# The shared expert's gate: Silu replaced by tanh on ScalarE and two VectorE operations

**Trace summary.** One profiled execution on the slowest core, in us unless ns is written; L12 is line 12 of the kernel. 1 busy time (PEld: TensorE's weight loads), 2 busy tenths in 40 slices (PEclk: granted clock), 3 DMA queues, 4 the chain that ended last, 5 costly groups with the idle time before them and its releaser, 6 DMA issues.

```text
span 1373.6 us, 25369 instructions
## 1 busy us (share of the span) xinstructions
PE 1294.1 (94%) x6528; PEld 881.8 (64%) x6528; DVE 943.5 (69%) x2301; ACT 698.8 (51%) x1187; POOL 743.9 (54%) x787
## 2 busy tenths in 40 slices
PE   6996999589999999999999999999999999989997
PEld 5785888256666666666666666666666666656664
DVE  6884777556766677677667766776677767656655
ACT  4554555155545555555455555554555455544452
POOL 1433222256665555655566566655655566657773
PEclk9998999699999999999999999999999999999999
DMA  5886222333323332332233333323323332334442
GB/s 184 265 242 194 65 77 63 86 83 96 88 83 100 99 96 90 103 99 88 81 99 101 97 97 95 96 89 98 99 81 97 99 100 86 99 98 133 160 153 94
DMA packets 109482, 149.59 MB, mean 109 GB/s; under 512 B 18912, under 2 KB 56928, under 8 KB 108192
## 3 DMA queue, kind: packets, MB, share of 16 engines
q1 hardware_dynamic: 109344, 148.00, 35.8%
HBM read 109.40 MB, written 38.14 MB: 107 GB/s over the span
## 4 chain that ended last, share of the span: by engine, by line
PE 65%; DVE 4%; issue 4%; ACT 4%; DMA 2%; SPq 1%; POOL 1%; DVEq 0%; ACTq 0%; POOLq 0%
PE expert_gu L1483 8%; PE expert_gu L84 6%; PE expert_gu L86 5%; PE expert_gu L85 5%; PE y_ps L1559 5%; PE score_ps L1540 5%; PE low_ps L84 4%; PE low_ps L86 4%; PE low_ps L85 4%; PE expert_out L84 4%; PE expert_out L86 4%; PE expert_out L85 4%; PE max_ps L1525 3%; PE y_ps L1525 2%; DMA piece_raw<-r_scr 1%
## 5 line engine op out<-in xcount | busy, mean ns | idle before, releaser
L1439 POOL TENSOR_TENSOR h<-h,scalar_rep 128x512 f32<-128x512 f32 (+1 forms) x128 | 165.4, 1292 | 366.1 <-DVE h L1198 308.1
L1306 ACT ACTIVATE prob<-score_ps 128x512 f32<-128x512 f32 x256 | 152.9, 597 | 335.0 <-PE score_ps L1540 333.1
L1130 DVE CUSTOM_DVE_ANT_0 max_ps<-max_ps,causal_bf 128x384 f32<-128x384 f32 (+3 forms) x357 | 169.6, 475 | 116.3 <-PE max_ps L1525 114.5
L84 PE MATMUL expert_gu<-x_hi,expert_w 128*128 128x512 f32 x384 | 187.3, 488 | 2.7 <-issue 2.7
L1382 POOL TENSOR_TENSOR eh_lo<-h,eh_hi 128x512 fp32r<-128x512 f32 (+1 forms) x128 | 161.4, 1282 | 16.4 <-ACT eh_hi L1255 13.3
L86 PE MATMUL expert_gu<-x_hi,expert_w 128*128 128x512 f32 x384 | 152.1, 396 | 0.0
L85 PE MATMUL expert_gu<-x_lo,expert_w 128*128 128x512 f32 x384 | 151.9, 396 | 0.0
L1540 PE MATMUL score_ps<-q_stack,k_stack 99*128 99x512 bf16 (+3 forms) x512 | 124.2, 303 | 7.2 <-ACT prob L1309 2.7
L1525 PE MATMUL max_ps<-k_stack,q_stack 96*128 96x384 bf16 (+3 forms) x357 | 108.8, 305 | 14.3 <-DVE row_max L1130 12.8
L84 PE MATMUL expert_out<-eh_hi,expert_w 128*128 128x512 f32 x256 | 111.6, 436 | 8.0 <-DVE eh_lo L1089 7.3
L1525 PEld LDWEIGHTS max_ps<-k_stack,q_stack 96*128 96x128 bf16 x357 | 34.7, 97 | 121.9 <-DVE row_max L1130 62.7
(11 more groups left out here) (209 smaller groups left out, 3194.0 us busy)
## 6 DMA issues: line engine op xcount, KB each, us to landing
soft_rep<-sw_scr SPq DMA_DIRECT2D x128, 128.0 KB
scalar_rep<-sw_scr SPq DMA_DIRECT2D x64, 256.0 KB, 3.5
qk_scr<-qk_split SPq DMA_DIRECT2D x64, 192.0 KB, 3.1
v_scr<-v_tok SPq DMA_DIRECT2D x8, 1024.0 KB, 4.0
v_stack<-v_scr SPq DMA_DIRECT2D x32, 256.0 KB, 3.2
y_scr<-low SPq DMA_DIRECT2D x32, 256.0 KB, 2.1
q_stack<-qk_scr SPq DMA_DIRECT2D x64, 96.0 KB
k_stack<-qk_scr SPq DMA_DIRECT2D x64, 96.0 KB
```

What stands on the lines that cost most here:

```text
L84: nc.tensor.matmul(out, w_hi, x_hi, start=start, stop=False)
L1130: nc.vector.tensor_tensor_reduce(out=bank[:, 0:wd], in0=bank[:, 0:wd], in1=g["causal_bf"][:, TT - wd:TT], scale=1.0, scalar=NEG, op0=ALU.a ...
L1306: nc.scalar.activation(o, s_ps[:], ACT.Exp, scale=SCALE).then_inc(exped, 1)
L1439: nc.gpsimd.tensor_tensor(h[c][rows], h[c][rows], srep[rows], ALU.mult).then_inc(scaled, 1)
```

**Old kernel.**

| what | value |
|---|---|
| time, median of 3 (lowest to highest) | 1374.2 us (1373.99 to 1377.9) |
| profiled execution, its own time | 1375.37 us |
| its span | 1373.6 us |
| busy: TensorE, VectorE, ScalarE, GpSimd | 94%, 69%, 51%, 54% |
| L621 (Silu), count and mean | 24, 599 ns |
| L574 (gate times up), count and mean | 24, 684 ns |

**Computes.**

```python
sh = jax.nn.silu(hidden_states @ sh_gate_W.T) * (hidden_states @ sh_up_W.T) @ sh_down_W.T
return y + sh
```

**Change tried.** ScalarE computes tanh(gate/2) where it computed Silu(gate). VectorE then computes (tanh + 1) x gate in one operation, and, once that is written, multiplies by 0.5 and by up in a second one. This gives the same product, since silu(g) = 0.5 g (1 + tanh(g/2)). A semaphore, opened, orders the two.

```diff
@@ -444,8 +444,8 @@
         out_ps = psum("out_ps", [P, KC, TT], F32)
         w_rounded, w_split = sem("sh_w_rounded"), sem("sh_w_split")
         y_in = [sem(f"sh_y_in{s}") for s in range(2)]
-        gate_up, gated, product, h_rounded, h_ready, summed, added = map(
-            sem, "sh_gate_up sh_gated sh_product sh_rounded sh_ready sh_summed sh_added".split())
+        gate_up, gated, opened, product, h_rounded, h_ready, summed, added = map(
+            sem, "sh_gate_up sh_gated sh_opened sh_product sh_rounded sh_ready sh_summed sh_added".split())
         W1 = lambda c, m: slice((m * KC + c) * P, (m * KC + c + 1) * P)
         W2 = lambda i, m: slice(SG + i * C + m * P, SG + i * C + (m + 1) * P)
 
@@ -571,7 +571,9 @@
                 def gate(t, s, j):
                     dve.wait_ge(gated, 3 * t + j + 1)
                     slot = slot_of(s, j)
-                    nc.vector.tensor_tensor(sg[slot][:], sg[slot][:], gu[slot][1][:], ALU.mult).then_inc(product, 1)
+                    nc.vector.scalar_tensor_tensor(sg[slot][:], sg[slot][:], 1.0, gu[slot][0][:], ALU.add, ALU.mult).then_inc(opened, 1)
+                    dve.wait_ge(opened, 3 * t + j + 1)
+                    nc.vector.scalar_tensor_tensor(sg[slot][:], sg[slot][:], 0.5, gu[slot][1][:], ALU.mult, ALU.mult).then_inc(product, 1)
 
                 def loaded(t, s):
 
@@ -618,7 +620,7 @@
                     slot = slot_of(s, j)
                     act.wait_ge(gate_up, 3 * t + j + 1)
                     reached(act, h_ready, 3 * t + j - 1)
-                    nc.scalar.activation(sg[slot][:], gu[slot][0][:], ACT.Silu).then_inc(gated, 1)
+                    nc.scalar.activation(sg[slot][:], gu[slot][0][:], ACT.Tanh, scale=0.5).then_inc(gated, 1)
 
                 def round_h(t, s, j):
                     act.wait_ge(product, 3 * t + j + 1)
```

**Outcome.** The edit hardly moved the run time (+0.44%).

| | before | after |
|---|---|---|
| time, median of 18 (lowest to highest) | 1375.76 us (1372.71 to 1378.79) | 1381.24 us (1378.1 to 1387.08) |
| profiled execution, its own time | 1375.37 us | 1378.10 us |
| its span | 1373.6 us | 1376.4 us |
| TensorE's first instruction of the shared expert | 122.05 us | 121.98 us |
| TensorE's first instruction of the experts' stage | 253.19 us | 256.80 us |

The ratio of the times is 1.0044, interval 1.0033 to 1.0054: the change makes the kernel slower by 4.5 to 7.4 us (the interval times 1375.76 us). The profiled execution of after is the quickest of its 18. It lies only 2.7 us above the profiled one of before, so the two traces are compared stretch by stretch and not by their ends.

What follows compares the result with a forecast made beforehand. TensorE, full at 16.00 of 16 us, was to be held by the ring through VectorE's sum: 7 x 0.8 = 5.6 us, less 0.4 in the first tile, 5.2 us slower. Forecast 1379.6 us, range 1376.5 to 1387.

Steps and rivals of the forecast that it cites:

- the main cause: Shared expert, VectorE: two extra operations ahead of the sum into y, 1.44 us, 0.8 us more than the slack.
- The ring: Shared expert: down, turned weights, soft_lo, next sum, down again; the delay repeats, 14.02 us becoming 15.46 against a 14.66 period.
- the rival that the prediction named: VectorE's chain: earlier exponential closes pauses, addition hides in 2.12 us idle, ending at 1374 us; within 0.3% 0.25, faster 0.03.
- the slack: Between the end of VectorE's sum into y (177.71) and TensorE's next down (178.35): 0.64 us.
- The table reloads: ScalarE, shared expert: removing two 1.28 us reloads per tile alone gives almost nothing, perhaps 0.4 us in the first tile.
- less 0.4 in the first: First tile, where TensorE waits for the routing and the exponential comes late: a gain of 0.4 us.
- the seven sums that the prediction had counted: Shared expert: seven tiles have a sum into y that delays the next down, 7 x 0.8 = 5.6 us.
- L524 in every tile: VectorE's L524 beside GpSimd's subtraction, 1.43 us in the first tile; if in each tile, up to 1 us per tile more.
- The stage behind should shift whole: Stage after the shared expert: begins after it and should shift whole with its delay, 5.2 us.

**Why the prediction was right.**

The forecast was 1379.6 us (1376.5 to 1387), slower by 0.3% or more with a chance of 0.72. Measured were 1381.24 us, 0.44% above the kernel before. The direction and the main cause were right; that the size came out close was partly luck, because two misses went opposite ways: the stage lost 3.6 us and not 5.2, and 1.8 to 2.5 us were lost behind it, where the forecast had nothing.

**The main cause.** VectorE's second operations in gates 0 and 1 lie ahead of its sum into y, and TensorE's down products for the next tile wait for that sum, since they write the same tile, out_ps. A tile took 14.66 us and now takes 15.42, and in six tiles TensorE waits for the sum, which it never did before: 6 x 0.76 = 4.5 us. With Silu and the table reloads kept and the second operation put into gates 0 and 1 alone, a tile took 15.4 us as well, the stage 5.95 us more than before and the kernel 1384.0 us beside 1375.0; with tanh and the second operation in gate 2 alone, which comes behind the sum, it took the same time from the first transpose to the experts as with none (118.71 us), and the kernel 1374.0 us.

**The ring, right.** The delay was said to repeat, because the next sum hangs on the down that was late. The prediction put a tile at 14.02 us (from down to the end of the next sum) + 1.44 (two operations) = 15.46 us against 14.66; the traces show 15.42. Each operation costs 0.71 us from start to start, as priced. Two small terms cancelled. The added operations lengthened the way to the sum by 1.26 us and not 1.44: the exponential, ready earlier, closed a pause of VectorE, which is the rival that the prediction named, worth 0.2 us a tile where it needed 0.8. And down starts 0.14 us behind the end of the sum, so that the slack was 0.50 us and not 0.64.

**The table reloads, right.** The prediction said that removing 1.28 us twice per tile gives almost nothing, since ScalarE waits for TensorE afterwards. With tanh and a single VectorE operation TensorE was full as before and the period stayed. ScalarE's timeline just had waits where the reloads had been. ScalarE in the kernel before:

```profile
169.89 0.60 ACT L621 ACTIVATE silu<-gu 128x512 f32<-128x512 f32 x1 [2.51 <-PE gu L86]
170.51 1.28 ACT L643 ACT_TABLE_LOAD   x1
171.81 0.42 ACT L643 ACTIVATE route_work<-route_work 128x256 f32<-128x256 f32 x1
```

With tanh the trace has one table load in the stage where there were 18: the exponential runs behind tanh without one. A load took 1283 ns in both kernels, and in the kernel before nothing more went with it in the rows above: Silu ended at 170.49 us, the load started at 170.51, and the exponential at 171.81, 0.02 us after the load.

**The first tile, mis-sized.** The term "less 0.4 in the first" came to 0.9 us. TensorE's first transpose of the routing comes 1.65 us sooner: the exponential without its reload lets VectorE begin the routing sooner, and L524 (VectorE's product for the scores) then also starts ahead of GpSimd's subtraction and takes 0.42 instead of 1.43 us. The prediction had counted only the first. But the products into flat_ps behind it wait for gate 1, whose second operation takes 0.7 us of that back. In a second execution of the changed kernel the transpose came 1.0 us sooner, counted from the stage's first product; there the granted clock was 0.50 for 5.6 us of these products instead of 4.0, which makes the other 0.6. And of the seven sums that the prediction had counted, the first delays nothing: it ended 0.44 us ahead of its down. Without the head start, with Silu kept, it did hold down, but by 0.2 us only, since VectorE still has pauses of 1.0 and 0.4 us for ScalarE ahead of that sum.

**L524 in every tile, the risk that did not come.** It was feared that the new order brings L524 and GpSimd together in each tile, at up to 1 us. In all eight tiles of the changed kernel it takes 0.42 to 0.43 us. In the tiles read it starts 0.1 to 0.2 us ahead of GpSimd's work, and it did so before the change as well: who starts first is not held. What was feared showed for L524 once, in the first tile of the kernel before: it started 0.13 us behind GpSimd's work and took 1.43 us, in the other seven tiles 0.42 to 0.43 us. One such meeting is in each steady tile of both kernels and was not noticed: L514, the routing's subtraction, took 0.42 us in the first two tiles of the kernel before, where it ran alone or started 0.22 us ahead of GpSimd's work, and 0.92 to 1.09 us from the third on, where it started 0.5 to 0.7 us behind the start of that work. Why the two slow each other down no trace shows.

```profile
182.20 1.29 POOL L676 TENSOR_TENSOR h_lo<-silu,h_hi 128x512 fp32r<-128x512 f32 x1 [3.59 <-ACT h_hi L627]
...
182.68 1.09 DVE L514 TENSOR_TENSOR route_work<-logits,row 128x256 f32<-128x256 f32 x1
```

**"The stage behind should shift whole", the step that failed.** It shifted, and more was added. The two profiled executions of the changed kernel lose another 2.5 and 1.8 us in the loop over the experts, where the loop returns to its start. There VectorE idled for 3.6 to 4.3 us ahead of its first instruction without waiting for any engine, and TensorE waited up to 2.1 us for it, where it had waited 0.6 at most. With the kernel before and nothing but 12 idle-time memsets in VectorE's program, as many operations as the change adds to it, the same idle time appeared (4.0 and 4.1 us) and the kernel took 1377.72 us beside 1375.12, a ratio of 1.0031 (1.0013 to 1.0049). With 116 memsets on top of the change the losses at the returns vanished. So what stands ahead of the loop in VectorE's program matters, and by that one trace not by its mere length. The memsets alone cost 1.1 us at the returns. What the change has beyond that goes with TensorE's clock: behind the wait of 1.9 to 2.1 us at the second return its granted clock fell from 1.00 to 0.50 for about 3.4 us, and 1.2 to 1.4 us went there; with the memsets it stayed at 1.00. ScalarE, too, idles for 2.4 to 4.5 us on issue at every return in all eight traces (2.7 and 3.3 in the kernel before), so VectorE is not alone in this. What takes this time no trace shows, and the block of 128 in the expectation of the run with 116 memsets was the author's guess. Of the two queues that the profile marks as instruction, q8 moved 0.92 MB in 56 packets, 16.4 KB each, in all eight traces, and q14 82 or 83 packets in the four traces whose returns cost at most 0.4 us each (the kernel before, tanh with one operation, the second operation in gate 2, 116 memsets) and 84 or 85 in the four with 3.6 us or more of idle time at both. What these packets hold and when they came is not shown.

**The sum.** Six tiles at 0.76 us, less 0.9 in the first, plus 2.5 at the returns make 6.1 us; with the returns of the second execution of the changed kernel (1.8) it is 5.4. Measured were 4.5 to 7.4 us. This adds the stretches that the change was seen to act on and leaves out the rest of the kernel.

**What stays open.** The profiled executions do not add up to this by themselves: the span of the one of after is 2.8 us longer than the one of before. From the experts' first instruction to the first attention product it took 53.9 us against 56.3. Its granted clock stayed at 1.00 from about 280 us on, while the one of before had a second stretch near 0.5 between about 283 and 287 us. Over the eight traces this stretch took 52.4 us where its mean granted clock was 0.84 and 56.9 where it was 0.75, and the kernels stand in no order in it: the kernel before with 12 memsets took 52.4 us, without them 56.3. Another 0.9 us came back behind 1203 us, where the loop ends. I take both for scatter between executions, but with one or two traces for each kernel that is not shown. With tanh and one VectorE operation the trace promised 2 us less than before and the measurement gave 0.8 us more (-0.6 to 2.1). The kernel with the second operation in gate 2, whose stage is as short, came out 1.1 us below the kernel before (2.6 below to 0.4 above). Why the first missed is not known. The range of the times also grew, from 6 us before to 9 us after.

**What to carry to other kernels.**

Before adding work to an engine that has idle time, find which instruction of it another engine waits for, and how much slack lies ahead of that one: here 0.64 us counted (0.50 after the handover from one engine to the other), and the 2.12 us of idle time behind it did not. Work placed behind that instruction was free: 118.71 us from the first transpose to the experts with it and without. The removed cost, 1.28 us twice a tile, ended in a wait for the busy engine and gave nothing back: the period stayed at 14.6 to 14.7 us. When an edit changes the number of instructions ahead of a long loop, look at each engine's first instruction after every return of the loop, since here 12 memsets added to the kernel before cost 1.1 us there, the first return being some 550 us behind them. Look at TensorE's granted clock there too: here 3.4 us at half clock followed a wait of 2.1 us and cost another 1.4.

**What the runs showed of the hardware.**

- At a return of a long loop VectorE idled for up to 4.4 us ahead of its first instruction with no engine to wait for, and this changed with the number of operations in its program ahead of the loop. Operations added to the kernel before, and the idle time put to issue at the first and second return:

| operations added to VectorE's program | first return | second return |
|---|---|---|
| 0 (kernel before) | none | none |
| 0 (tanh, one operation) | none | 2.9 us |
| 4 (second operation in gate 2) | 3.1 us | 3.1 us |
| 8 (second operation in gates 0 and 1) | 4.4 us | 4.2 us |
| 12 (the change; once more) | 3.8; 3.6 us | 4.3; 3.9 us |
| 12 (memsets) | 4.0 us | 4.1 us |
| 128 (the change and 116 memsets) | none | 3.2 us |

- "None" hides a delay that is shorter than VectorE's wait for TensorE at that point, which is 2.8 us. At up to 3.2 us the products behind a return came at most 0.4 us later; at 3.6 to 4.4 us a return cost 0.7 to 3.2 us. The kernel with tanh and one operation has the same VectorE program as the kernel before, so 2.9 us of issue and 2.8 us of waiting for TensorE are about the same idle time.
- TensorE's granted clock fell from 1.00 to 0.50 at four of these returns, each time behind a wait of TensorE for VectorE of 1.9 to 2.1 us, and stayed there for 3.4 us; the products of the next tile came 0.9 to 1.7 us later still. After waits of 1.3 to 1.8 us at other returns it stayed at 1.00.
- A table load of ScalarE took 1.28 us in the shared expert's stage, and between Silu and the exponential 0.02 us lay on either side of it.
- L524, a VectorE product over 128x256, took 1.43 us instead of 0.42 when it started 0.13 us behind a GpSimd subtraction of 1.29 us, and 0.42 us when it started 0.1 to 0.2 us ahead of one; the GpSimd operation then took 1.35 to 1.49 us.
